# A slab's left-over block, sums and turns moved into the first five pairs of the next slab

### What does this kernel compute?

```python
support = x @ weight
mask = (adj != 0).astype(support.dtype)
rank = jnp.cumsum(mask, axis=1)
deg = rank[:, -1:]
k = jnp.minimum(deg, 100.0)
pos = rank - (deg - k)
w = mask * jnp.where(pos > 0, 0.5 ** (k - pos), 0.0)
x = layernorm(x + w @ support + bias)
```

### What does the change do?

A list `evictions` now gives the order of all blocks, with the left-over block (OVER) of a slab behind the first pair of the next slab. Each chain has four weight buffers in place of two. The additions of the new slab's first blocks wait until the old sums are copied out, and are made three at a time in its second pair (a semaphore `freed` guards the buffer that this holds longest). VectorE adds `x` in pair 2, and TensorE turns the sums in pair 3 (chain 0) and pair 4 (chain 1); the other chain's count then goes first. The normalisation starts at pairs 6 and 8 in place of 2 and 6. Numbers of semaphores' values are now looked up in the list (not shown). The last slab's left-over block, sums and turns stay at the end.

```diff
-    NORM_FIRST, NORM_LAST = (2, 6), (4, 8)
+    WTS = 4
+    ADD_X, TURN = 2, (3, 4)
+    NORM_FIRST, NORM_LAST = (6, 8), (8, 10)
...
-        wts = [[sb(f"wts{c}_{i}", [P, ROWS], bf16) for i in range(2)] for c in CS]
+        wts = [[sb(f"wts{c}_{i}", [P, ROWS], bf16) for i in range(WTS)] for c in CS]
...
+        evictions = []
+        for i in range(STEPS):
+            evictions += [(LO, i), (HI, i)]
+            if i > 0 and i % PAIRS == 0:
+                evictions.append((OVER, i // PAIRS - 1))
+        evictions.append((OVER, SLABS - 1))
+        number = {what: e for e, what in enumerate(evictions)}
+        def turning(e):
+            b, i = evictions[e]
+            return i % PAIRS if b == LO and i >= PAIRS and i % PAIRS in TURN else None
+        def chains_of(e):
+            return [c for c in CS if TURN[c] != turning(e)] + [c for c in CS if TURN[c] == turning(e)]
...
             def weigh(e, c):
+                b, i = evictions[e]
                 act.wait_ge(counted[c], e + 1)
-                act.activation(wts[c][e % 2][:, :].bitcast(u16), count[c][:, :], ACT.Relu,
+                if b == HI and i > 1 and i % PAIRS == 1:
+                    act.wait_ge(freed[c], i // PAIRS)
+                act.activation(wts[c][e % WTS][:, :].bitcast(u16), count[c][:, :], ACT.Relu,
                                scale=float(OWN)).then_inc(wts_ready[c], 1)
...
-            for slab in range(SLABS):
-                for n in range(EVACS):
-                    for c in CS:
-                        weigh(slab * EVACS + n, c)
...
+            for e, (b, i) in enumerate(evictions):
+                for c in chains_of(e):
+                    weigh(e, c)
+                if b == LO and i > 1 and i % PAIRS == 1:
                     for c in CS:
-                        weigh(slab * EVACS + n, c)
...
+                        copy_sums(i // PAIRS - 1, c)
+            for c in CS:
+                copy_sums(SLABS - 1, c)
...
                 for c in CS:
+                    if slab > 0 and n == 0:
+                        carry_last(slab - 1, c)
+                    if slab > 0 and n == ADD_X:
+                        add_x(slab - 1, c)
+                    if slab > 0 and n == TURN[c]:
+                        take_turned(slab - 1, c)
                     if slab > 0 and n == NORM_FIRST[c]:
                         norm_first(slab - 1, c)
                     if slab > 0 and n == NORM_LAST[c]:
                         norm_last(slab - 1, c)
-                if n == PAIRS - 1:
-                    for c in CS:
-                        carry_last(slab, c)
-                    for c in CS:
-                        add_x(slab, c)
-                    for c in CS:
-                        take_turned(slab, c)
...
+            def added_after(e):
+                b, i = evictions[e]
+                if b == OVER:
+                    return [] if i < SLABS - 1 else [e - 1]
+                if i < PAIRS:
+                    return [e - 1] if e > 0 else []
+                slab, n = divmod(i, PAIRS)
+                if (b, n) == (HI, 0):
+                    return []
+                if (b, n) == (HI, 1):
+                    return [number[LO, i - 1], number[HI, i - 1], number[LO, i]]
+                return [e - 1]
+
             pe.wait_ge(sup_lower, 5)
...
+            for e, (b, i) in enumerate(evictions):
+                slab, n = divmod(i, PAIRS)
                 for c in CS:
-                    pe.wait_ge(wts_ready[c], (slab + 1) * EVACS)
-                    add_up((slab + 1) * EVACS - 1, c)
-                for c in CS:
-                    turn_sums(slab, c)
+                    if TURN[c] == turning(e):
+                        pe.wait_ge(wts_ready[c], e)
+                        turn_sums(slab - 1, c)
+                for c in chains_of(e):
+                    if e > 0:
+                        pe.wait_ge(wts_ready[c], e)
+                    if TURN[c] == turning(e):
+                        pe.wait_ge(norm_steps[c], (slab - 1) * NORM + TURNED)
+                    if b == OVER:
+                        count_left_over(i, c)
+                    else:
+                        count_pair(i, c, b)
+                    for k in added_after(e):
+                        add_up(k, c)
```

More of the change, by code:

```diff
@@ L33, in bass_decayed_graph_layernorm @@
     TILES = ROWS // P
-    HI, LO = 0, 1
+    HI, LO, OVER = 0, 1, 2
     UNITS = 8
@@ L56, in bass_decayed_graph_layernorm @@
     LEFT = 2 * PAIRS
-    EVACS = 2 * PAIRS + 1
-    CARRIES = PAIRS + 1
     ADDED, TURNED, STATS, MOMENTS, VAR, CENTRED, SCALED = range(1, 8)
@@ L151, in bass_decayed_graph_layernorm @@
         sums_copied = [sem(f"sums_copied{c}") for c in CS]
+        freed = [sem(f"freed{c}") for c in CS]
         turns_made = [sem(f"turns_made{c}") for c in CS]
@@ L156, in bass_decayed_graph_layernorm @@
         stored_last = [sem(f"stored_last{c}") for c in CS]
+        evictions = []
[10 more added lines that the diff above has]
+            return [c for c in CS if TURN[c] != turning(e)] + [c for c in CS if TURN[c] == turning(e)]
+        carries = []
+        for i in range(STEPS):
+            carries.append(i)
+            if i > 0 and i % PAIRS == 0:
+                carries.append((OVER, i // PAIRS - 1))
+        carries.append((OVER, SLABS - 1))
+        carry_number = {what: k for k, what in enumerate(carries)}
         units = [(HI, 0), (HI, 1)]
@@ L312, in save_row @@
                     for c in CS:
-                        pool.wait_ge(counted[c], (slab - X_BUFFERS + 1) * EVACS)
+                        pool.wait_ge(counted[c], number[OVER, slab - X_BUFFERS] + 1)
                 for c in CS:
-                    pool.wait_ge(carried[c], slab * CARRIES + n + 1)
+                    pool.wait_ge(carried[c], carry_number[i] + 1)
                 pool.dma_start(left[slab % X_BUFFERS][LEFT + n:LEFT + n + 1, :, :],
@@ L344, in weigh, with copy_sums @@
             def weigh(e, c):
+                b, i = evictions[e]
                 act.wait_ge(counted[c], e + 1)
-                act.activation(wts[c][e % 2][:, :].bitcast(u16), count[c][:, :], ACT.Relu,
+                if b == HI and i > 1 and i % PAIRS == 1:
+                    act.wait_ge(freed[c], i // PAIRS)
+                act.activation(wts[c][e % WTS][:, :].bitcast(u16), count[c][:, :], ACT.Relu,
                                scale=float(OWN)).then_inc(wts_ready[c], 1)
-            for slab in range(SLABS):
-                for n in range(EVACS):
-                    for c in CS:
-                        weigh(slab * EVACS + n, c)
-                if slab == 0:
-                    act.wait_ge(consts_made, 9)
-                    act.wait_ge(bias_loaded, 16)
-                for c in CS:
[L357 to L361, removed]
+            def copy_sums(slab, c):
+                act.wait_ge(summed[c], slab + 1)
+                if slab > 0:
+                    act.wait_ge(turns_made[c], slab)
+                else:
+                    act.wait_ge(bias_loaded, 16)
+                act.activation(sums[c][:, :], acc[c][:, :], ACT.Identity, bias=bias_sb[:, 0:1],
+                               scale=scales[:, 1:2]).then_inc(sums_copied[c], 1)
+            for e, (b, i) in enumerate(evictions):
+                for c in chains_of(e):
+                    weigh(e, c)
+                if b == LO and i > 1 and i % PAIRS == 1:
+                    for c in CS:
+                        copy_sums(i // PAIRS - 1, c)
+            for c in CS:
+                copy_sums(SLABS - 1, c)
         @block.vector
@@ L368, in compare @@
                 if i >= MASKS[b]:
-                    slab, n = divmod(i - MASKS[b], PAIRS)
                     for c in CS:
-                        dve.wait_ge(counted[c], slab * EVACS + 2 * n + (2 if b == HI else 1))
+                        dve.wait_ge(counted[c], number[b, i - MASKS[b]] + 1)
                     if b == HI:
@@ L381, in compare_left @@
                     for c in CS:
-                        dve.wait_ge(counted[c], (slab - X_BUFFERS + 1) * EVACS)
+                        dve.wait_ge(counted[c], number[OVER, slab - X_BUFFERS] + 1)
                 dve.tensor_scalar(left[slab % X_BUFFERS][0:LEFT, :, :], left_adj[:, :, :], 0.0, None,
@@ L394, in carry @@
                 else:
-                    e = slab * EVACS + 2 * (n - 1)
+                    e = number[LO, i - 1]
                     dve.wait_ge(wts_ready[c], e + 1)
-                    dve.tensor_tensor(row, wts[c][e % 2][0:1, :].bitcast(u16), own, ALU.add)\
+                    dve.tensor_tensor(row, wts[c][e % WTS][0:1, :].bitcast(u16), own, ALU.add)\
                        .then_inc(carried[c], 1)
             def carry_last(slab, c):
-                e = slab * EVACS + 2 * (PAIRS - 1)
+                e = number[LO, (slab + 1) * PAIRS - 1]
                 dve.wait_ge(wts_ready[c], e + 1)
                 dve.wait_ge(consts_made, 11)
```

(68 more changed lines are left out.)

### What does the profiler show before the change?

The page is one execution under the profiler, slowest core; times in us unless marked ns, Lnnn a source line. Parts: engine busy times, 40 slices in busy tenths (PEclk is TensorE's granted clock), DMA queues, the critical chain, the costliest instruction groups (busy, mean ns, idle before and its releaser), DMA issues.

```text
span 770.0 us, 8646 instructions
## 1 busy us (share of the span) xinstructions
PE 621.0 (81%) x2791; PEld 251.1 (33%) x2791; DVE 525.3 (68%) x717; ACT 520.7 (68%) x539; POOL 179.4 (23%) x175
## 2 busy tenths in 40 slices
PE   2547798888877996888887988888886996888893
PEld 2412233333323442332333433333333432333331
DVE  0766666676738986666757977766665986767656
ACT  0226676777766885676776877777674885777783
POOL 4011121132112541111212531213111541112021
PEclk9999999999999999999999999999998999999998
DMA  9999999999998999999999999999999999999900
GB/s 214 371 328 387 377 395 375 401 406 402 405 335 267 397 380 352 404 389 387 409 407 286 394 378 402 406 396 409 407 407 312 345 362 380 395 410 406 392 26 29
DMA packets 75749, 275.88 MB, mean 358 GB/s; under 512 B 8886, under 2 KB 8886, under 8 KB 75578
## 3 DMA queue, kind: packets, MB, share of 16 engines
q1 hardware_dynamic: 71050, 272.17, 94.5%
q0 software_dynamic: 4576, 2.11, 1.0%
q10 hardware_dynamic: 80, 1.05, 0.6%
HBM read 272.68 MB, written 2.10 MB: 357 GB/s over the span
## 4 chain that ended last, share of the span: by engine, by line
DMA 54%; SPq 17%; PE 13%; DVE 10%; issue 3%; ACT 2%; POOLq 0%; DVEq 0%; POOL 0%; ACTq 0%
DMA adj_ring<-in_adj_blocks 51%; SPq L208 16%; PE count L570 5%; PE acc L596 4%; DVE mask_hi L375 3%; DMA left<-mask_hi 2%; PE count L565 2%; ACT wts L346 2%; DVE mask_lo L375 2%; DVE mask_hi L397 2%; DVE sums L450 1%; PE count L604 1%; DVE support L437 1%; ACT sums L360 1%; PE count L582 1%
## 5 line engine op out<-in xcount | busy, mean ns | idle before, releaser
L346 ACT ACTIVATE wts<-count 128x1024 uint16<-128x1024 f32 x520 | 504.9, 1025 | 204.8 <-PE count L570 193.6
L596 PE MATMUL acc<-wts,support 128*128 128x512 bf16 x1024 | 307.6, 382 | 0.0
L316 POOL DMA_DIRECT2D left<-mask_hi x128 | 129.8, 1014 | 540.8 <-DVE mask_hi L397 456.4
L375 DVE TENSOR_SCALAR mask_hi<-adj_ring 128x2048 bf16<-128x2048 f32 (+1 forms) x130 | 159.7, 1229 | 112.0 <-DMA adj_ring<-in_adj_blocks 72.9
L570 PE MATMUL count<-mask_hi,count_all 128*128 128x512 bf16 x512 | 153.0, 380 | 98.7 <-DVE mask_hi L397 83.7
L375 DVE TENSOR_SCALAR mask_lo<-adj_ring 128x2048 bf16<-128x2048 f32 x128 | 156.4, 1222 | 81.1 <-DMA adj_ring<-in_adj_blocks 72.3
L397 DVE TENSOR_TENSOR mask_hi<-wts,mask_hi 1x1024 bf16<-1x1024 uint16 x248 | 166.7, 673 | 5.9 <-ACT wts L346 5.9
L565 PE MATMUL count<-mask_lo,count_lo 128*128 128x512 bf16 x512 | 154.5, 384 | 4.1 <-DVE support L437 4.0
L570 PE MATMUL count<-mask_hi,count_hi 128*128 128x512 bf16 x512 | 154.0, 383 | 0.8 <-ACT wts L346 0.8
L596 PEld LDWEIGHTS acc<-wts,support 128*128 128x128 f16 x1024 | 100.6, 98 | 123.7 <-issue 4.4
L570 PEld LDWEIGHTS count<-mask_hi,count_all 128*128 128x128 bf16 x512 | 42.1, 97 | 186.5 <-issue 138.0
(11 more groups left out here) (68 smaller groups left out, 101.3 us busy)
## 6 DMA issues: line engine op xcount, KB each, us to landing
adj_ring<-in_adj_blocks SPq DMA_DIRECT2D x254, 1024.0 KB, 19.3
left_adj<-in_adj_blocks SPq DMA_DIRECT2D x16, 128.0 KB, 12.5
left<-mask_hi POOLq DMA_DIRECT2D x128, 4.0 KB, 5.8
adj_ring<-in_adj_blocks SPq DMA_DIRECT2D x2, 896.0 KB
out<-result POOLq DMA_DIRECT2D x6, 256.0 KB, 7.8
x_cols<-in_x_columns ACTq DMA_DIRECT2D x1, 1024.0 KB, 7.5
x_cols<-in_x_columns SPq DMA_DIRECT2D x1, 1024.0 KB, 11.3
out<-result SPq DMA_DIRECT2D x2, 256.0 KB, 2.0
```

Of the source, the lines that this page charges most:

```text
L316: pool.dma_start(left[slab % X_BUFFERS][LEFT + n:LEFT + n + 1, :, :], mask[HI][i % MASKS[HI]][0:1, :, :]).then_inc(row_saved[i % MASKS[HI] ...
L346: act.activation(wts[c][e % 2][:, :].bitcast(u16), count[c][:, :], ACT.Relu, scale=float(OWN)).then_inc(wts_ready[c], 1)
L375: dve.tensor_scalar(mask[b][k][rows, :, :], adj_ring[u % UNITS][rows, :, :], 0.0, None, ALU.not_equal).then_inc(mask_ready[b], 1)
L596: now = mm(sums_of[h], sup.rearrange("p s d -> p (s d)"), wts[c][e % 2][:, h * BANK:(h + 1) * BANK], start=k == 0, stop=k == EVACS - 1, sk ...
```

### How fast was the old version?

| what | value |
|---|---|
| time, median of 3 runs | 770.22 us (762.42 to 774.38) |
| profiled execution, its own time | 771.86 us |
| its span | 770.0 us |
| PE busy | 621.0 us (81%) |
| DVE busy | 525.3 us (68%) |
| ACT busy | 520.7 us (68%) |
| POOL busy | 179.4 us (23%) |
| HBM read | 272.68 MB, 357 GB/s over the span with the writes |
| share of the chain that ended last | DMA 54%, SyncE's queue 17%, PE 13%, DVE 10% |

### Faster or slower?

New time over old: 0.9847, so faster.

The changed kernel takes 757.65 us (median of 13 runs, 754.84 to 761.4), the kernel before 770.39 us in the same 13 rounds (762.42 to 777.65). The ratio is 0.9847, 95% interval 0.9816 to 0.9878: faster by 1.5%, or 12.7 us by the medians, a gain clear of noise and less than 2%. The profiled execution has a span of 755.8 us.

The account below looks back on a forecast made before the run. The prediction took the adjacency stream to bound the kernel, with about 25 us lost at slab ends. Some 20 us would come back, so 770.2 - 20 = 750 us, with 741 to 764 as range.

Parts of the forecast that it names:

- The stream bounds the kernel: Around the change the adjacency stream sets the time; most slices away from slab ends show 394 to 409 GB/s.
- 25 us lost at the slab ends, because VectorE holds the loads back: First three slab ends: late comparisons free no ring buffers, loads run dry; 9.9, 5.7 and 9.3 us lost against 405 GB/s.
- the term for what comes back: At the slab ends, some 20 us of the 25 us lost were expected to return.
- The lag of the moved work would not reach the loads: Per slab end 8 to 12 us of lag, mostly covered by eight ring buffers holding about 20 us of stream.
- strongest other way: Turns and delayed additions outlast the ring, costing 10 us more per slab end: about 790 us, likelier near 765; no separate chance.
- Start and last slab's tail unchanged: The kernel's start and the last slab's tail were expected to stay the same, with no gain or loss there.
- the sum in the prediction: Loss against 405 GB/s in the 19.25 us slices holding the first three slab ends, together about 25 us.

### Why was the prediction right in its direction and too large in its size?

The prediction was 750 us, with 741 to 764 as range. The measured 757.65 us lies in the range, but "faster by over 2%" had the chance 0.68, and what came, a gain within 2%, had 0.27.

**Main cause of the outcome.** In the kernel before, VectorE waited in program order for the old slab's sums and so made no comparison for 21.7 us at the first slab end (17.1 and 17.4 us at the others); no ring buffer came free, and the DMA engines' busy share fell to 0.76, 0.88 and 0.73 in the worst five microseconds of the three slab ends. In the changed kernel comparisons start at most 6.1 us apart there and the share stays at 1.01 or more. The kernel is 12.7 us faster. Four comparisons put into that idle time of the kernel before, and nothing else, made it 0.9 per cent faster (763.6 against 769.3 us), of the change's 1.5; the rest of the gain was not divided between comparisons and counts that go on. The gain is no more, because the loads of the left-over rows (four of 128 KB a slab) stand in the queue at the same place and slow the stream by themselves: with those loads made in the first slab alone (later slabs use the first slab's rows again) the changed kernel took 740.2 us and the kernel before 774.2 us, a difference of 34 us.

**The stream bounds the kernel: right.** Away from the dips the changed kernel reads at 404 to 409 GB/s, and its comparisons at the slab end wait for data (2.90, 1.67 and 2.95 us).

**25 us lost at the slab ends, because VectorE holds the loads back: the amount was read rightly, the reason was only half of it. This is the step that failed.** The 224 GB/s at 225 to 230 us, beside VectorE's 0.00 of 5 us, was taken for loads run dry. But the same row had a DMA share of 1.03: the engines had packets all the time, and those packets were slow. Some 15 us of such loss remain at the slab ends of the changed kernel. With the left-over loads issued ten pairs later the slow packets left the slab end (405 to 409 GB/s there) and came up at 280 to 290 us instead. So the term for what comes back was 20 us where the measured gain is 12.7, and only about 25 - 15 = 10 us of that come from the slab ends; the rest was gained outside them, told below, where the prediction had counted nothing.

**The lag of the moved work would not reach the loads: right.** The prediction's strongest other way was that turns and delayed additions stall the chains longer than the ring covers, for about 765 us or more; 757.65 us alone would not rule it out. With no left-over loads in the later slabs, the changed kernel held 406 GB/s through 225 to 240 us, with all of the old slab's work inside the new slab's first pairs. The bubbles exist: TensorE was busy for 1.85 of 5 us at 245 us, at the turn of the first chain's sums, but the rate stayed at 410 GB/s. How long the lag itself was, 8 to 12 us a slab end by the prediction, was not measured.

**Start and last slab's tail unchanged: right, to about 2 us.** The last comparison that the kernel before makes ahead of the first slab end starts at 217.82 us, and the same one in the changed kernel at 219.62 us. From the last comparison to the end of the span it is 755.8 - 724.1 = 31.7 us after and 770.0 - 739.6 = 30.4 us before.

**Two losses that lay on each other.** The prediction had no term for this. In the kernel before, the slow loads took their time while the queue would have been empty anyway: taking them out of the later slabs gained nothing (774.2 against 772.8 us), and moving them off the slab end made it slower (787.1 us). When the change took the stall away, the loads became visible.

**A loss outside the slab ends, too.** After a slab end the kernel before read slowly for a while with its DMA engines busy; the sum in the prediction looked only at the slices of the slab ends. The kernel before, in 20 us windows:

```profile
280.00:300.00 20.00, 16.52 (x75) 6.29 (x73) 10.94 (x13) 14.38 (x16) 2.52 (x4) 1.00 1.00 357
300.00:320.00 20.00, 15.68 (x69) 5.81 (x68) 14.74 (x17) 13.48 (x14) 2.34 (x3) 1.00 1.02 389
```

and the changed kernel in the same stretches:

```profile
280.00:300.00 20.00, 18.74 (x83) 7.46 (x86) 17.91 (x21) 15.85 (x17) 19.05 (x6) 1.00 1.02 406
300.00:320.00 20.00, 17.39 (x78) 6.77 (x78) 13.01 (x15) 15.18 (x16) 1.94 (x4) 1.00 1.03 409
```

That is (49 + 20) x 20 us / 405 = 3.4 us after the first slab end, part of what came back. Why the stream is slower there stays open. An empty queue ahead of it is not needed: the changed kernel with its loads ten pairs later read 364 GB/s from 250 to 275 us at a share of 1.01, and its queue had not been empty.

### What carries over to other kernels?

A low DMA rate has two readings, and here the busy share beside it told which: at 0.76 and 0.78 engines stood without packets, and comparing earlier brought the share back to 1; at 1.01 to 1.05 the packets themselves were slow, and the dip went only with the loads that it came with. Look for the same dip in a place where the suspected cause is absent (here the first slab). And where two losses share the same microseconds, removing one pays only for the part that the other does not cover: test each with the other taken away.

### What did the runs show of the hardware?

Four loads of 128 KB in the same queue cost the stream far more than their bytes. The DMA view of the changed kernel, first for 225 to 240 us, then for 300 to 315 us (packets, MB, rate; the share of the engines' time):

```profile
DMA packets 1212, 4.15 MB, mean 276 GB/s; under 512 B 207, under 2 KB 207, under 8 KB 1210
...
q1 hardware_dynamic: 1114, 4.11, 101.5%
...
DMA packets 1716, 6.13 MB, mean 409 GB/s; under 512 B 223, under 2 KB 223, under 8 KB 1716
...
q1 hardware_dynamic: 1588, 6.12, 102.1%
```

At the same share the queue moved 4.11 MB in place of 6.12 MB. Packets under 512 B were no more than in the fast stretch (207 and 223), and nearly all others lie between 2 and 8 KB, so it is not small pieces that slow it.

Nor are only the packets of the four loads slow. The records of single packets in the same trace have 490 of 4 KB in this queue that begin from 226 to 235 us; none took under 200 ns, and their median is 294 ns, where from 205 to 222 us it is 160 ns. The four loads make only 128 packets of 4 KB, so the ring's own packets beside them were slowed too.

Two things are special in these loads: they read one row of each group of 128 rows, and the groups lie 128 rows of 16 KB apart, which is 2 MB; and they write 32 partitions each, where the ring's loads write 128. Which of the two is the cause was not tried.

The Trainium skill, "DMA: Bandwidth & Descriptors", section "Latency and other measured facts", reports that copies between HBM tensors are slow when a tile's rows lie a large power of two apart, 164 GB/s per direction at 2 MiB, and calls channel aliasing an inference. The 232 and 234 GB/s measured here, for loads into SBUF of which most bytes are the ring's, agree in direction; as no run here padded the distance, it stays a candidate.
